# Upper and lower halves in the third block: products of two rounded parts in place of fp32 products, with a regrouped softmax pipeline

## What was changed

All matmuls of the last block except the turns and the fold of the heads now work on fp32r operands. ScalarE rounds each operand to its upper part and VectorE subtracts it from the whole for the lower part. A projection or MLP product is the sum of three matmuls (upper x upper, upper x lower, lower x upper). For a score, the upper and lower parts of q of one head (64 rows each) are stacked into the 128 rows of the array, and k is doubled in the same way, so that two matmuls give all four products; for the mix, the upper and lower parts of v stand side by side and are folded together at the end by a product with two stacked identities. Rows of 625 are padded to two halves of 314. There is one score buffer and two buffers for turned probabilities, the mix goes six steps behind and by halves of the nodes, the loops over the two layers are unrolled, weights are loaded in another order, and the last two normalisations and the stores go tile by tile. The lines that the diff takes out stand in the functions above; of those that it adds this is the core:

```diff
+NH = 314
+NQ = 2 * NH
...
+            sp.wait_ge(msg_ready, done(CH + AHEAD - 1))
+            sp.wait_ge(h_ready, 1)
+            sp.wait_ge(xt_psum, 2 * NT + 1)
+            load_w(0, 0)
+            load_columns(0)
+            load_bias_rows(0)
+            sp.dma_start(mb1_c[:, :], p3["b1"]).then_inc(l3_rows, 16)
             sp.wait_ge(back_psum, NT)
+            load_w(0, 1)
+            load_w(0, 2)
+            sp.wait_ge(proj, KD)
...
+        def three(out_, a, b, start, stop):
+            for n, (i, j) in enumerate(((0, 0), (0, 1), (1, 0))):
+                mm = nc.tensor.matmul(out_, a[i], b[j], start=start and n == 0, stop=stop and n == 2)
+            return mm
...
+            for l in range(LAYERS):
...
+                        u = w * KD + m
+                        if u >= 4:
+                            pe.wait_ge(qk_hi_out, l * 2 * KD + u - 3)
+                            pe.wait_ge(qk_lo_out, l * 2 * KD + u - 3)
+                        for k in range(KD):
+                            if m == 0:
+                                pe.wait_ge(w3_lo_out, split_done(l, w, k))
+                            for h in range(2):
+                                mm = three(PS[:, u % 4 * 2 + h, 0:NH],
+                                           [part[w][:, k, m * P:(m + 1) * P] for part in (w3_hi, w3_lo)],
+                                           [part[:, k, h * NH:(h + 1) * NH] for part in (x3_hi, x3_lo)],
+                                           k == 0, k == KD - 1)
+                        mm.then_inc(proj, 1)
...
+                        bank = t if w == 2 else (5 + t) % 8
+                        if w == 2 or t < 3:
+                            pe.wait_ge(qk_hi_out, l * 2 * KD + KD + bank // 2 + 1)
+                            pe.wait_ge(qk_lo_out, l * 2 * KD + KD + bank // 2 + 1)
                         else:
+                            pe.wait_ge(v_summed, l * NT + bank + 1)
                         for k in range(KD):
+                            mm = three(PS[0:T, bank, :],
+                                       [part[:, k, t * T:(t + 1) * T] for part in (x3_hi, x3_lo)],
+                                       [part[w][:, k, :] for part in (w3_hi, w3_lo)], k == 0, k == KD - 1)
                         mm.then_inc(proj, 1)
...
                 def score(n):
                     h, t = divmod(n, NT)
+                    if n >= 1:
+                        pe.wait_ge(score_out, l * STEPS + n)
+                    for a in range(2):
+                        for part in (k_hi, k_lo):
+                            mm = t_.matmul(PS[0:T, a, 0:NH], q_s[:, h, t * T:(t + 1) * T],
+                                           part[:, h, a * NH:(a + 1) * NH], start=(part is k_hi), stop=(part is k_lo))
                     mm.then_inc(score_psum, 1)
                 def turn(n):
+                    pe.wait_ge(probs_out, l * STEPS + n + 1)
+                    if n >= 2:
+                        pe.wait_ge(turn_hi, l * STEPS + n - 1)
+                        pe.wait_ge(turn_lo, l * STEPS + n - 1)
                     for st in range(NT):
+                        mm = t_.transpose(PS[0:T, turn_bank(n) + st // 4, st % 4 * P:st % 4 * P + T],
                                           probs[:, n % 2, st * T:(st + 1) * T], identT)
                     mm.then_inc(turn_psum, 1)
...
+                def mix(h, items):
+                    for i in items:
+                        a, i = divmod(i, 2 * NT)
+                        st, lower = divmod(i, 2)
+                        if i == 0:
+                            pe.wait_ge(turn_hi, l * STEPS + h * NT + TILES_IN[a])
+                            pe.wait_ge(turn_lo, l * STEPS + h * NT + TILES_IN[a])
+                            if h > 0:
+                                pe.wait_ge(mixed_out, (l * HEADS + h - 1) * 2 + a + 1)
+                        mm = t_.matmul(PS[:, 6 + a, 0:NH], val[:, st, h, :], probs_t[h % 2][lower][:, st, a * NH:(a + 1) * NH],
+                                       start=(i == 0), stop=(i == 2 * NT - 1))
+                        if i == 2 * NT - 1:
+                            mm.then_inc(mixed_part, 1)
+                def fold_heads(t, heads):
+                    for h in heads:
+                        mm = t_.matmul(PS[0:T, t, h * HD:(h + 1) * HD], mixed_h[:, h, t * T:(t + 1) * T], fold[:, :],
+                                       start=True, stop=True)
+                    if heads[-1] == HEADS - 1:
+                        mm.then_inc(heads_psum, 1)
...
                 for n in range(STEPS):
                     if n + 1 < STEPS:
                         score(n + 1)
+                    if n >= MIX_LAG:
+                        h, part = divmod(n - MIX_LAG, NT)
+                        mix(h, range(4 * part, 4 * part + 4))
                     turn(n)
...
+        def act_x_hi(act, turn):
+            for t in range(NT):
+                act.wait_ge(x3_psum, turn * NT + t + 1)
+                nc.scalar.copy(x3_hi[:, :, t * T:(t + 1) * T], PS[:, t, 0:KD * T].rearrange("p (k n) -> p k n", n=T)
+                               ).then_inc(x3_hi_out, 1)
...
+                def round_w(w, k=None):
+                    act.wait_ge(w3_in[w], 16 * (l + 1))
+                    at = slice(0, KD) if k is None else slice(k, k + 1)
+                    a_.copy(w3_hi[w][:, at, :], w3_raw[w][:, at, :]).then_inc(w3_hi_out, 1)
...
+                    act.wait_ge(mixed_part, l * 2 * HEADS)
+                else:
+                    act.wait_ge(back_psum, NT)
+                for k in range(KD):
+                    round_w(0, k)
+                act_x_hi(act, l)
+                round_w(1)
+                act.wait_ge(b3_in, 64 * (l + 1))
+                for m in range(KD):
+                    act.wait_ge(proj, l * PROJS + m + 1)
+                    for h in range(2):
+                        rows_ = half_rows(h)
+                        ins = a_.activation(in_halves(q_s[rows_, 2 * m + h, :]), two_halves(m % 4 * 2, rows_), ACT.Identity,
+                                            bias=bq_c[rows_, m:m + 1])
+                    ins.then_inc(qk_hi_out, 1)
...
+                for m in range(KD):
+                    act.wait_ge(proj, l * PROJS + KD + m + 1)
+                    for h in range(2):
+                        rows_ = half_rows(h)
+                        for to in (rows_, half_rows(1 - h)):
+                            ins = a_.activation(in_halves(k_hi[to, 2 * m + h, :]), halves(m % 4 * 2, rows_.stop, rows_.start),
+                                                ACT.Identity, bias=bk_c[rows_, m:m + 1])
+                    ins.then_inc(qk_hi_out, 1)
...
                 def exponent(n):
+                    act.wait_ge(score_out, l * STEPS + n + 1)
+                    if n >= 2:
+                        act.wait_ge(turn_psum, l * STEPS + n - 1)
+                    a_.activation(probs[:, n % 2, :], scores[:, n % 2, :], ACT.Exp, bias=top[:, n % 4:n % 4 + 1], scale=-1.0,
+                                  accum_out=denom[:, n % NT, n // NT:n // NT + 1]).then_inc(probs_out, 1)
+                def keep_hi(n):
+                    act.wait_ge(turn_psum, l * STEPS + n + 1)
                     h, t = divmod(n, NT)
...
+                def keep_mixed(h, a):
+                    act.wait_ge(mixed_part, (l * HEADS + h) * 2 + a + 1)
+                    a_.copy(mixed_h[:, h, a * NH:(a + 1) * NH], PS[:, 6 + a, 0:NH]).then_inc(mixed_out, 1)
...
+            v.memset(x3_hi[:, :, N:NQ].bitcast(F32), 0.0)
+            v.memset(x3_lo[:, :, N:NQ].bitcast(F32), 0.0)
+            for t in range(NT):
+                dve.wait_ge(x3_hi_out, turn * NT + t + 1)
+                at = slice(t * T, (t + 1) * T)
+                v.tensor_tensor(x3_lo[:, :, at], PS[:, t, 0:KD * T].rearrange("p (k n) -> p k n", n=T),
+                                x3_hi[:, :, at].bitcast(F32), ALU.subtract).then_inc(x3_lo_out, 1)
...
+                def rest_of_w(w, k=None):
+                    dve.wait_ge(w3_hi_out, split_done(l, w, k or 0))
+                    at = slice(0, KD) if k is None else slice(k, k + 1)
+                    v.tensor_tensor(w3_lo[w][:, at, :], w3_raw[w][:, at, :], w3_hi[w][:, at, :].bitcast(F32),
+                                    ALU.subtract).then_inc(w3_lo_out, 1)
+                def rest_of_head(to, hi, psum, bias):
+                    return v.scalar_tensor_tensor(out=in_halves(to), in0=psum, scalar=bias, in1=in_halves(hi).bitcast(F32),
+                                                  op0=ALU.add, op1=ALU.subtract)
...
+                def mask_(n):
+                    dve.wait_ge(score_psum, l * STEPS + n + 1)
+                    if n >= 2:
+                        dve.wait_ge(probs_out, l * STEPS + n - 1)
+                    v.tensor_tensor_reduce(out=in_halves(scores[:, n % 2, :]), in0=halves(0, T),
+                                           in1=in_halves(mask[:, n % NT, :]), scale=-float(HD) ** -0.5, scalar=-3 * FAR,
```

(149 more changed lines are left out.)

429 lines of the change are left out of this document (210 added, 219 removed).

## The program it belongs to

```python
def _L3_gnn_ref(x, edge_index, edge_type, edge_repre, Wq, bq, Wk, bk, Wv, bv, Ws, bs, W1, b1, W2, b2, ln_g, ln_b):
    N, E, H, D, C, L = (625, 10000, 8, 64, 512, 2)
    ...
    for l in range(L):
        q = (x @ Wq[l] + bq[l]).reshape(N, H, D)
        k = (x @ Wk[l] + bk[l]).reshape(N, H, D)
        v = (x @ Wv[l] + bv[l]).reshape(N, H, D)
        a = (q[dst] * k[src]).sum(-1) * scale
        amax = jax.ops.segment_max(a, dst, num_segments=N)
        amax = jnp.where(jnp.isfinite(amax), amax, 0.0)
        e = jnp.exp(a - amax[dst])
        denom = jax.ops.segment_sum(e, dst, num_segments=N)
        alpha = e / (denom[dst] + 1e-16)
        agg = jax.ops.segment_sum(alpha[:, :, None] * v[src], dst, num_segments=N).reshape(N, C)
        x = agg + (x @ Ws[l] + bs[l]) + enc
    x = layer_norm(x, ln_g, ln_b)
    x = jax.nn.relu(x @ W1 + b1) @ W2 + b2 + x
    x = layer_norm(x, ln_g, ln_b)
    return x + enc
```

## Where the time went without the edit

| what | value |
| --- | --- |
| median of three runs | 1867.86 us |
| the profiled execution, time / span | 1865.9 us / 1864.2 us |
| PE, DVE, ACT busy over the span | 1550.4 us (83%), 895.7 us (48%), 736.3 us (39%) |
| first layer, idle PE before its products | 1312 to 1332 us, the last 16.7 us waiting for a DMA of weights and bias rows |
| first layer, steps / second layer, steps | 1404 to 1527 us / 1616 to 1740 us |
| the way from the heads to the next product | 1527 to 1545 us and 1740 to 1768 us |
| MLP products | 1768 to 1837.5 us |
| last normalisations and store | 1837.5 to 1864.2 us |
| granted TensorE clock over the profiled execution | 0.924 |

### Its profile

How to read it: one execution, slowest core, us unless ns; L and a number is a source line. 1 busy time by engine, 2 the same in 40 slices (tenths; PEclk the granted TensorE clock), 3 DMA queues, 4 the chain that set the end, 5 groups by cost and what they waited for, 6 DMA issues and landing times.

```text
span 1864.2 us, 24522 instructions
## 1 busy us (share of the span) xinstructions
PE 1550.4 (83%) x6434; PEld 1082.5 (58%) x6434; DVE 895.7 (48%) x1881; ACT 736.3 (39%) x1619; POOL 450.8 (24%) x394
## 2 busy tenths in 40 slices
PE   1857998869999799995599999988598979899594
PEld 1645676658887688884255555556355656466361
DVE  6701111156666676675589888821213331333604
ACT  1212333246666544441366666623114532155210
POOL 2676676500000100000366666610000000000000
PEclk9877999989999899997699999998799998999797
DMA  7445555451000133313476667600302000200000
GB/s 243 135 125 164 163 151 159 113 194 40 0 0 0 71 116 115 121 73 114 135 206 200 201 195 203 185 0 0 118 0 102 1 0 0 90 0 0 1 0 27
DMA packets 77829, 175.36 MB, mean 94 GB/s; under 512 B 14419, under 2 KB 28231, under 8 KB 73438
## 3 DMA queue, kind: packets, MB, share of 16 engines
q1 hardware_dynamic: 53870, 116.04, 18.1%
q0 software_dynamic: 23920, 58.85, 12.1%
HBM read 137.68 MB, written 37.00 MB: 94 GB/s over the span
## 4 chain that ended last, share of the span: by engine, by line
PE 60%; DMA 17%; DVE 8%; SPq 5%; issue 4%; ACT 3%; POOL 1%; DVEq 0%; POOLq 0%; ACTq 0%; PEldq 0%
PE PS L639 10%; DMA x_times_w<-annex 9%; PE PS L580 8%; DMA arena<-x_plus_b_e,xT 4%; PE PS L552 4%; PE PS L1490 4%; PE PS L573 4%; PE PS L1501 4%; PE PS L1536 3%; PE PS L1515 3%; SPq L407 3%; PE PS L1524 2%; PE PS L1197 2%; PE PS L1264 2%; PE PS L1574 2%
## 5 line engine op out<-in xcount | busy, mean ns | idle before, releaser
L1146 POOL DMA_INDIRECT arena<-x_plus_b_e,xT x203 | 202.2, 996 | 378.9 <-DMA xT<-sorted_rows 304.8
L501 POOL DMA_INDIRECT sorted_rows<-annex,pairs x160 | 198.6, 1241 | 77.1 <-issue 77.1
L552 PE MATMUL PS<-mat_hi,x_hi 128*125 128x512 f32 x340 | 146.2, 430 | 60.8 <-ACT annex L670 49.3
L1350 DVE TENSOR_TENSOR arena<-PS,arena 128x512 f32<-128x512 f32 x203 | 140.3, 691 | 34.7 <-PE PS L1189 17.2
L552 PE MATMUL PS<-mat_lo,x_hi 128*125 128x512 f32 x340 | 142.0, 418 | 0.0
L552 PE MATMUL PS<-mat_hi,x_lo 128*125 128x512 f32 x340 | 141.3, 415 | 0.0
L1600 ACT ACTIVATE arena<-arena 125x625 f32<-125x625 f32 x80 | 65.4, 817 | 180.3 <-DVE arena L1688 180.2
L1684 DVE CUSTOM_DVE_ANT_0 arena<-PS,pairs 125x625 f32<-125x625 f32 x80 | 64.6, 808 | 143.7 <-PE PS L1515 143.3
L573 PE MATMUL PS<-hot_src,hot_dst 128*125 128x512 f32 (+1 forms) x400 | 104.8, 344 | 28.7 <-DVE hot_src L881 28.7
L1188 PE MATMUL PS<-w_e_hi,attr_t 128*128 128x512 f32 x203 | 123.2, 607 | 0.0
L552 PEld LDWEIGHTS PS<-mat_hi,x_hi 128*125 128x125 f32 x340 | 67.7, 199 | 91.0 <-ACT annex L670 62.6
(11 more groups left out here) (225 smaller groups left out, 3171.1 us busy)
## 6 DMA issues: line engine op xcount, KB each, us to landing
x_times_w<-annex SPq DMA_DIRECT2D x85, 250.0 KB
arena<-x_times_w SPq DMA_DIRECT2D x17, 1250.0 KB
wadj<-in_L_W_rel SPq DMA_DIRECT2D x8, 1024.0 KB, 16.5
arena<-in_L_W_rel SPq DMA_DIRECT2D x8, 1024.0 KB, 14.9
annex<-in_L_W SPq DMA_DIRECT2D x4, 2048.0 KB, 9.9
sorted_rows<-wadj SPq DMA_DIRECT2D x16, 442.0 KB, 4.9
xT<-sorted_rows SPq DMA_DIRECT2D x103, 68.0 KB
annex<-sorted_rows SPq DMA_DIRECT2D x5, 1360.0 KB, 5.8
```

Source lines behind the costliest of these rows:

```text
L501: g.indirect_dma_start(out=table, out_offset=bass.IndirectOffsetOnAxis(ap=pos_i[:, c:c + 1], axis=0), in_=rows[:, c, :], in_offset=None).t ...
L552: mm = nc.tensor.matmul(PS[0:T, bank_of(j, t), :], a[:, at:at + T], b[:, k, :], start=(k == 0 and n == 0), stop=(k == KD - 1 and n == 2))
L1146: g.indirect_dma_start(out=x_src[:, j, :], out_offset=None, in_=xb_rows, in_offset=bass.IndirectOffsetOnAxis(ap=row_buf[:, j, SRCI:SRCI + ...
L1350: v.tensor_tensor(msg_in[:, j % 4, :], PS[:, edge_bank(j), :], x_src[:, j, :], ALU.add).then_inc(msg_sum, 1)
```

## A guess before measuring

TensorE was taken to set the pace before, ScalarE to be longest in a step after. Gains 28 + 76 + 12 + 13 + 13 + 5 - 5 = 142 us off 1867.9 gave 1726 us, 8 in 10 between 1690 and 1765.

## Timing with the edit

The edit saved 8.1% of the run time.

| | before | after |
| --- | --- | --- |
| median of four runs | 1868.93 us (1863.4 to 1875.83) | 1717.47 us (1715.25 to 1720.95) |
| span of the profiled execution | 1864.2 us | 1719.2 us |
| last block: from the last matmuls of the block before to the end of the span | 558.1 us | 409.9 us |

The kernel takes 0.919 of its former time, 95% interval 0.9154 to 0.9225, or 151.5 us less by the medians.

A forecast was written before the change was run, and what follows sets the result against it.

The forecast's parts named there:

- the main term: Attention steps of the third block: 3.1 us each falls to 2.15 us, over 80 steps a gain of 76 us.
- the projections: Third block, both layers: split fp32r products bring q and k to 29 us, v and s to 28; 28 us gained in all.
- the MLP: MLP of the third block: split fp32r products give 12 of its 69 us.
- The mis-sized term: Length of one attention step: 2.15 us with waits, from TensorE 1.8, ScalarE 1.9 (longest) and VectorE 1.7 us.
- the 0.25 us of waits on top: Attention step: waits added to ScalarE's 1.9 us to reach 2.15 us a step.
- The rival: Attention steps, one score buffer: no overlap, about 4.5 us each, 112 lost against 66 gained, 1914 us; slower by over 1%: 0.02.
- The small terms: Outside steps, projections and MLP: Wq loaded ahead 13 us, last normalisations 13, heads to next product 5, splitting and fold costing 5.
- Loading the first weights ahead: Before the first layer: Wq loaded ahead gains 13 of the 20 idle us.
- the last normalisations tile by tile: End of the kernel: tile-wise last normalisations gain 13 of 26 us.
- The heads to the next product: Way from the heads to the next product: 5 us gained; splitting weights and the longer fold add some 5 us.

## Review

### Why the prediction was right, and which terms were off

The forecast was 142 us less, 1726 us, and the measured time is 1717.47 us, 151.5 us less. The direction, the range and the main term were right. That the sum came so close is in part luck: the steps gave 15 us more than forecast, the projections and the MLP together 15 us less. **The main cause is the attention step: 2.91 us before and 1.755 us after in the middle of a layer; the 80 steps and the mixing behind them took 246.9 us and now take 156.0, 90.9 of the 148.2 us that the last block gained.**

**That it needs both halves of the change, the fp32r form of the matmuls and the new order of the steps, was not in the forecast.** I counted TensorE's work in a step (2.76 to 1.8 us) and called the rest waits. With only the 512-column matmuls of the old kernel's steps made fp32r, one for each and the lower parts left out, its TensorE work was down to about 1.5 us (mix 0.45, score 0.47, turns 0.53), yet the step stayed at 2.29 us and the kernel took 1813.54 us. With the new pipeline but fp32 matmuls in the steps, the step was 2.66 us and the kernel took 1785.99 us. Form alone 0.62 us, pipeline alone 0.25 us, together 1.16 us. The reason is in the old loop of two steps, 5.81 us: 2.16 us were mix and score, which the form shortens, and 3.65 us were turn, mask, exponential, copy and hand-overs, which it does not touch. The new order takes the mix and the copy out of that loop, but while matmuls fill 2.66 us of a step, there is nothing for it to win.

**The mis-sized term was the step: 2.15 us forecast, 1.95 measured in the same count.** That count spreads the mixing behind the last step over the 40 steps: 123.5 / 40 = 3.09 us before and 78.0 / 40 = 1.95 us after (1.755 between masks), so the gain forecast at 76 us is 90.9. Two steps of the reasoning failed. I named ScalarE as the longest engine at 1.9 us, adding the 0.19 us record of the accumulator to exponential, copy and mixed copies; in the trace the copy starts 0.82 us after the start of an exponential that itself takes 0.82 us, so the record adds nothing, and in the middle of a layer ScalarE was busy for 31.8 of 35.1 us. And the 0.25 us of waits on top had no row behind it. What sets the step, beside TensorE's own work, is the single score buffer: 0.89 us from the start of a score to its mask, 0.81 us of mask, 0.06 us to the next score, 1.76 in all. When two of the 13 matmuls of a step, those that mix the lower parts, were left out, TensorE had 0.3 us less to do in each step and the step stayed at 1.755 us (1714.85 us for the kernel). In the first six steps of each layer of the kernel as changed, which mix nothing yet, TensorE has 0.58 us less to do, and the masks start 1.74 to 1.76 us apart as well. TensorE's own work is equally long in the kernel as changed, so the two limits coincide; that a shorter score loop alone would not help either is read from the trace, where the matmuls of a step follow each other without a gap, and was not tried.

**The rival, that the step serialises for want of buffers and ends at 1914 us, did not occur, but it was not far from a real danger.** With the same PSUM space divided the other way, two score buffers and one for turned probabilities, a step took 3.09 us and the kernel 1832.78 us. What sets that step is a loop of turn, score, mask and subtraction; 107 of the 115 us that it costs are the longer steps, and most of the rest is four or five steps at the start of each layer that took 4.16 us, at a granted clock of 0.50. The turned buffer is held by two engines in turn (ScalarE's copy, then VectorE's subtraction behind a mask), the score buffer by one.

**The projections gave 18.5 us where 28 were forecast.** The matmuls are sized right: q and k took 1352.28 - 1322.24 = 30.0 us in the first layer (29 forecast), v 13.95 and the skip product 14.24 us (28 together). What was left out is what comes between: 2.3 us in which TensorE waited for the lower part of the skip weights, and 0.9 us from the last product to the first score. VectorE made that lower part only after those of k (written twice, 16 pieces of 0.87 us), the sum of input and skip bias (2.8 us) and the first tiles of v, and behind ScalarE's rounding of the same weights (1.8 us); its own subtraction took 2.3 us. In the second layer the wait was as long, the granted clock fell from 1.00 to 0.50 of full speed behind it, and the skip product took 15.8 us. It does not always fall there: in the run that leaves out only the matmuls mixing the lower parts, whose projections are the same code, it stayed at 1.00 behind the same wait and the skip product took 14.2 us; with 1.2 us less for q at a higher mean clock (0.91 against 0.83), the projections of the second layer took 60.5 us instead of 63.3. With one fp32 matmul in place of the three, the projections took 71.8 and 72.1 us, so the split is worth 19.2 us for both layers under the same evictions.

**The MLP gave 6.2 us where 12 were forecast.** The 57 us left by the forecast are its two products at the full-clock paces (192 matmuls of 0.145 us are 28 us, 120 of 0.23 are 27.6) and little else; they took 30.6 and 29.4 us, with 3.0 us between them for rounding and subtracting the last hidden rows. The granted clock accounts for most of the rest. Windows at the start of the MLP (us, busy time of PE, PEld, DVE, ACT, POOL, granted clock), first before, then after:

```profile
1768.37:1771.00 2.63, 2.63 (x10) 1.96 (x11) 2.12 (x1) 0.16 (x1) 0.00 (x0) 1.00 0.00 0
```

```profile
1645.56:1648.00 2.44, 2.44 (x9) 2.44 (x10) 1.70 (x3) 2.44 (x6) 0.00 (x0) 0.50 0.00 0
1648.00:1651.00 3.00, 3.00 (x13) 3.00 (x13) 0.00 (x0) 0.37 (x1) 0.00 (x0) 0.50 0.03 5
1651.00:1654.00 3.00, 3.00 (x21) 3.00 (x21) 0.54 (x1) 1.46 (x2) 0.00 (x0) 0.94 0.01 3
```

Before, TensorE was already at 2.4 GHz when the MLP began; after, it ran at 1.2 GHz for the first 5.4 us, 22 matmuls in 5.44 us where 314 columns take 0.145 us at full clock, so about 2.3 us are lost here; behind the 3.0 us wait it was at 1.2 GHz again, for 1.8 us at least. The run that leaves out only the matmuls mixing the lower parts has the same MLP and had more clock in it. Its two products and those of the kernel as changed, same columns:

```profile
1645.56:1676.20 30.64, 30.62 (x192) 30.36 (x192) 17.02 (x26) 13.04 (x20) 0.00 (x0) 0.91 0.01 1
1679.18:1708.57 29.39, 29.38 (x120) 23.16 (x120) 19.16 (x46) 1.62 (x8) 0.00 (x0) 0.95 0.08 22
```

```profile
1631.91:1661.47 29.56, 29.54 (x192) 29.28 (x192) 17.03 (x26) 12.72 (x19) 0.00 (x0) 0.94 0.01 1
1664.45:1692.52 28.07, 28.06 (x120) 22.16 (x120) 19.16 (x46) 1.62 (x8) 0.00 (x0) 1.00 0.08 23
```

The first pair is the kernel as changed, the second that run: 60.6 us for the MLP instead of 63.0, with the wait of 3.0 us in both. So the wait is the code's, while the clock behind it differs from one execution to the next. With one fp32 matmul for each MLP product in the new kernel the MLP took 76.4 us, against 69.2 before the change, and showed the same wait (3.0 us) and a clock of 0.92 and 0.95 over its two products.

**The small terms held.** Loading the first weights ahead gave 12.9 us (13 forecast), the last normalisations tile by tile 16.1 us (13 forecast): they took 26.7 us behind the last matmul and take 10.6, and the first three tiles are out of the way while the MLP's second product still runs. The heads to the next product gave 3.6 us, where I had 5 gained and 5 lost. None of these three was undone by itself; their sizes are read from the two traces between the same events.

**Products of split operands pay because an fp32 matmul costs almost four times an fp32r one.** An fp32 product of 512 columns took 0.859 us and an fp32r one 0.231 us, 3.7 times less, so three are cheaper than one. The Trainium skill, "FP8 and Floating Point Precision", section "TensorE Precision Notes", says that true fp32 takes four passes through the array, upper and lower parts against each other. The two measured paces agree with that, save that an fp32r matmul, at 0.231 us, is a little dearer than a quarter of 0.859 (0.215 us).

### What to carry to other kernels

When an engine is busy 83% of the span, look for the loop before counting on its work: add up what stands between two instances of the same instruction in the chain of waits, and ask of each piece whether the change shortens it or takes it out of the loop. A faster matmul and a better order can each be worth little alone and much together. Where PSUM is short, give the second buffer to the data that more engines hold one after the other, counting what stands ahead of the release in the releasing engine's queue. And a split into upper and lower parts puts work on ScalarE and VectorE: what they make last for the next product decides whether TensorE waits.

### What the runs showed of the hardware

- The busy time of PE did not move (34.94 us in 35 us) when two of the matmuls in each step were left out; the busy time of the weight loads did, from 34.69 us of 35.10 to 29.88 us of 35.00.
- TensorE's clock came back after unequal times in alike places: before the MLP the turns began at 1763.30 us and the granted clock was 1.00 from 1768.37 us on in the kernel before; after the change the turns began at 1639.17 us and the clock was still 0.50 until 1651 us. Behind an idle stretch of TensorE of 2.1 us in the projections it fell to 0.50 in the second layer (1525 us) and not in the first (1368 us), nor in either layer of the run without the matmuls that mix the lower parts. What made the difference is open; it moved single stretches of the same code by 2 to 3 us.
- An fp32r matmul of 314 columns followed the one before it after 0.145 us, one of 512 columns after 0.231 us. Two halves of 314 columns (0.29 us) cost less than 512 and 114 columns, which took 0.34 us together in an earlier block of the kernel before: the short matmul was dearer than its columns.
